# The last two expert tiles added by one-hot products, and the low-rank products of layer 1 moved into the router

**Trace summary.** The page is one execution under the profiler, slowest core; times in us unless marked ns, Lnnn a source line. Parts: engine busy times, 40 slices in busy tenths (PEclk is TensorE's granted clock), DMA queues, the critical chain, the costliest instruction groups (busy, mean ns, idle before and its releaser), DMA issues.

```text
span 594.3 us, 13562 instructions
## 1 busy us (share of the span) xinstructions
PE 558.6 (94%) x5398; PEld 355.5 (60%) x5399; DVE 301.9 (51%) x529; ACT 226.2 (38%) x360; POOL 103.5 (17%) x88
## 2 busy tenths in 40 slices
PE   8998999999999999897799999999999999879787
PEld 5765656566565656567555555555555775747574
DVE  1353454545544545437643443443442647786696
ACT  1234434334343343431143343343343036665425
POOL 0002111111021111100222122122111611623002
PEclk9999999999999999986999999999999799999889
DMA  8104051414233150002300010011010810000001
GB/s 328 83 1 186 7 199 35 168 35 169 72 131 138 64 201 2 18 14 67 105 28 28 26 35 26 26 35 35 18 26 19 233 59 3 2 2 1 0 1 67
DMA packets 11467, 40.07 MB, mean 67 GB/s; under 512 B 2089, under 2 KB 5857, under 8 KB 10161
## 3 DMA queue, kind: packets, MB, share of 16 engines
q1 hardware_dynamic: 9617, 34.71, 16.4%
q0 software_dynamic: 1824, 4.98, 2.6%
HBM read 35.23 MB, written 4.46 MB: 67 GB/s over the span
## 4 chain that ended last, share of the span: by engine, by line
PE 76%; DVE 8%; issue 7%; DMA 4%; ACT 3%; POOL 1%; SPq 0%; DVEq 0%; POOLq 0%; ACTq 0%
PE ps L654 15%; PE ps L479 9%; PE ps L549 9%; PE ps L689 8%; PE ps L302 5%; PE ps L504 4%; PE ps L493 3%; PE ps L673 3%; PE ps L529 3%; PE ps L516 2%; DVE arena L1208 2%; PE ps L286 2%; PE ps L454 2%; PE ps L294 2%; PE ps L762 2%
## 5 line engine op out<-in xcount | busy, mean ns | idle before, releaser
L654 PE MATMUL ps<-experts,arena 128*64 x304 | 97.0, 462 | 1.2 <-ACT arena L1007 1.2
L658 PE MATMUL ps<-arena 128*64 128x352 f32 x288 | 91.9, 462 | 0.0
L479 PE MATMUL ps<-hn,arena 128*128 128x480 f32 x192 | 83.8, 579 | 3.6 <-ACT arena L930 1.0
L654 PEld LDWEIGHTS ps<-experts,arena 128*64 128x64 f32 x304 | 40.0, 137 | 42.7 <-issue 37.3
L1187 DVE TENSOR_TENSOR arena<-ps,arena 128x480 f32<-128x480 f32 x32 | 19.5, 652 | 88.0 <-PE ps L493 88.0
L1650 POOL TENSOR_TENSOR arena<-arena,stat 128x960 f32<-128x960 f32 x16 | 28.8, 1800 | 186.5 <-DVE stat L1200 186.5
L479 PEld LDWEIGHTS ps<-hn,arena 128*128 128x128 f32 x192 | 34.4, 189 | 42.6 <-issue 32.9
L302 PE MATMUL ps<-mean_w 128*128 128x128 f32 x360 | 52.9, 312 | 6.9 <-ACT experts L1139 2.9
L549 PE MATMUL ps<-arena 128*128 128x480 f32 x128 | 55.7, 578 | 1.6 <-DMA arena<-w_out_dram 1.6
L302 PEld LDWEIGHTS ps<-mean_w 128*128 128x128 f32 x360 | 50.5, 225 | 9.3 <-issue 4.1
L689 PE MATMUL ps<-experts,arena 128*64 x228 | 53.2, 383 | 0.8 <-DVE arena L1349 0.8
(11 more groups left out here) (224 smaller groups left out, 884.1 us busy)
## 6 DMA issues: line engine op xcount, KB each, us to landing
experts<-experts_dram SPq DMA_DIRECT2D x8, 2176.0 KB, 9.0
arena<-w_qkv_dram SPq DMA_DIRECT2D x8, 512.0 KB, 3.6
arena<-w_out_dram SPq DMA_DIRECT2D x8, 256.0 KB, 2.6
arena<-ys SPq DMA_DIRECT2D x4, 480.0 KB, 6.8
experts<-w_up_dram SPq DMA_DIRECT2D x1, 1024.0 KB, 10.7
experts<-w_down_dram SPq DMA_DIRECT2D x1, 1024.0 KB, 12.7
arena<-x_patches_dram SPq DMA_DIRECT2D x2, 480.0 KB, 5.5
arena<-x_patches_dram SPq DMA_DIRECT2D x1, 960.0 KB, 9.1
```

The source lines that it names most:

```text
L479: mm = pe.matmul(bank(banks[n]), w_qkv[:, k, col:col + P], hn[:, k, c * GC:(c + 1) * GC, 0:GRP], start=(k == 0), stop=(k == DK - 1))
L654: mm = pe.matmul(ps[0:HALF, j, 0:FH], x_T[:, b, k, 0:HALF], experts[:, e, k * 2 * F + j * FH:k * 2 * F + (j + 1) * FH], start=(k == 0), st ...
L658: mm = pe.matmul(ps[HALF:P, j, 0:FH], x_T[:, b, k, HALF:P], up_b[:, k, j * FH:(j + 1) * FH], start=(k == 0), stop=(k == DK - 1))
```

**Old kernel.**

| what | us |
|---|---|
| median of 3 runs | 596.18 (593.88 to 598.02) |
| the profiled execution, its own time | 596.44 |
| its span in the profile | 594.3 |
| PE busy | 558.6 (94%) |
| DVE busy | 301.9 (51%) |
| ACT busy | 226.2 (38%) |
| POOL busy | 103.5 (17%) |

**Reference program.**

```python
# layer 0, experts
scores = softmax(xt @ router_w)
expert_weights, expert_idx = top_k(scores, 2)
h = gelu(einsum('td,edf->tef', xt, w1)) * einsum('td,edf->tef', xt, v1)
y = einsum('tef,efd->ted', h, w2)
out = sum(expert_weights[:, :, None] * take_along_axis(y, expert_idx[:, :, None], axis=1), axis=1) + bias
# layer 1, attention
def lora_linear(x, w, b, la, lb):
    return x @ w + b + 2.0 * (x @ la @ lb)
```

**Patch.**

`y_sb` of tiles 17 and 18 is no longer scattered. Each is split into three bf16 parts (`split_y`), and TensorE adds it to the PSUM of the turned rows by products with a one-hot matrix (`last_hot`: slot's token against `token_row`). `ys` is zeroed by a DMA at the start of the kernel. The loads of `ys` wait for 17 scatters and for the up products of tile 17. The low-rank products, with the identity product of the weight in the same PSUM group, run inside the router, in place of `keep_warm` matmuls, and ScalarE copies the sums back. Zero fills are moved and cut into smaller pieces.

```diff
@@ SyncE
+            sp.wait_ge(zeros_set, 1)
+            sp.dma_start(ys[0:TOPK * T, :].rearrange("(t p) d -> p t d", p=TT),
+                         zeros[0:TT, :].unsqueeze(1).broadcast_to([TT, TOPK * NT, D])).then_inc(ys_zeroed, 16)
...
+            sp.dma_start(lora, a["lora"]).then_inc(att1_in, 16)
+            sp.dma_start(w_att, a["w_att"]).then_inc(att1_in, 16)
+            sp.dma_start(cut(9856, 512), a["w_proj"]).then_inc(att1_in, 16)
...
+            sp.wait_ge(lora_added, 6)
+            sp.dma_start(token_row, a["token_row"]).then_inc(token_in, 16)
+            sp.dma_start(small1, a["small1"]).then_inc(small1_in, 16)
+            sp.wait_ge(last_hot_set, 2)
+            sp.wait_ge(up_done, 4 * (NSLOT - 1))
             for b in range(2):
-                sp.wait_ge(y_stored[b], 16 * ((NSLOT + 1 - b) // 2))
+                sp.wait_ge(y_stored[b], 16 * ((NSLOT - 1 - b) // 2))
@@ TensorE, router
-            keep_warm(pe, 14)
+            def fold_att(k, n):
+                pe.matmul(ps[:, 2 * k + n, 0:384], ident[:, :], w_att[:, k, n * 384:(n + 1) * 384],
+                          start=True, stop=False)
+                pe.matmul(ps[:, 2 * k + n, 0:384], lora_att_a[:, k * P:(k + 1) * P],
+                          lora_att_b[:, n * 384:(n + 1) * 384], start=False, stop=True).then_inc(lora_done, 1)
...
+            fold_att(0, 0)
+            fold_att(0, 1)
+            fold_att(1, 0)
+            keep_warm(pe, 2)
...
-            keep_warm(pe, 8)
+            fold_att(1, 1)
+            fold_proj(0)
+            fold_proj(1)
@@ TensorE, behind the last expert tile
-            pe.wait_ge(att1_in, 48)
-            for k in range(DK):
-                for n in range(2):
-                    pe.matmul(ps[:, 2 * k + n, 0:384], lora_att_a[:, k * P:(k + 1) * P],
-                              lora_att_b[:, n * 384:(n + 1) * 384], start=True, stop=True)
-                mm = pe.matmul(bank(4 + k, D), lora_proj_a[:, k * P:(k + 1) * P], lora_proj_b, start=True, stop=True)
-            mm.then_inc(lora_done, 1)
-            keep_warm(pe, 16)
-            pe.wait_ge(lora_added, 1)
-            for t in range(NT):
-                if t == 4:
-                    keep_warm(pe, 8)
-                pe.wait_ge(y_mixed, t + 1)
-                for m in range(DK):
-                    mm = pe.transpose(ps[:, 2 * (t // 4) + m, (t % 4) * TT:(t % 4 + 1) * TT],
-                                      y_got[0:TT, 0, t, m * P:(m + 1) * P], ident[0:TT, 0:TT])
-                mm.then_inc(y_turned, 1)
+            def add_last(c, n, w):
+                rows = HALF if n else P
+                pe.wait_ge(y_split, 3 * n + w + 1)
+                for m in range(DK):
+                    mm = pe.matmul(bank(2 * c + m), y_parts[n][0:rows, w, m * P:(m + 1) * P],
+                                   last_hot[0:rows, n, c * TC:(c + 1) * TC], start=(n == 0 and w == 0),
+                                   stop=(n == 1 and w == 2), skip_group_check=True)
+                return mm
+            def add_rows(c):
+                pe.wait_ge(hid_set, 2 * NSLOT)
+                add_last(c, 0, 0)
+                pe.wait_ge(y_mixed, 4 * c + 4)
+                for m in range(DK):
+                    for t in range(4 * c, 4 * c + 4):
+                        pe.matmul(ps[:, 2 * c + m, (t % 4) * TT:(t % 4 + 1) * TT], y_got[0:TT, 0, t, m * P:(m + 1) * P],
+                                  ident[0:TT, 0:TT], start=False, stop=False, skip_group_check=True)
+                add_last(c, 0, 1)
+                add_last(c, 0, 2)
+                add_last(c, 1, 0)
+                add_last(c, 1, 1)
+                add_last(c, 1, 2).then_inc(y_turned, 1)
+            for c in range(NC):
+                add_rows(c)
@@ ScalarE
+            act.wait_ge(att1_in, 48)
+            act.activation(lora_att_a, lora_att_a, ACT.Copy, scale=LORA_SCALE).then_inc(lora_scaled, 1)
+            act.activation(lora_proj_a, lora_proj_a, ACT.Copy, scale=LORA_SCALE).then_inc(lora_scaled, 1)
             act.wait_ge(route_step, LOGITS_LESS)
...
+            for i in range(4):
+                k, n = i // 2, i % 2
+                act.wait_ge(lora_done, i + 1)
+                act.activation(w_att[:, k, n * 384:(n + 1) * 384], ps[:, i, 0:384], ACT.Copy).then_inc(lora_added, 1)
...
+            act.wait_ge(down_done, NSLOT)
+            for n in range(4):
+                act.activation(v1B_flat[:, n * 1024:(n + 1) * 1024].rearrange("p (r d) -> p r d", d=D),
+                               zeros[:, :].unsqueeze(1).broadcast_to([P, 4, D]), ACT.Copy).then_inc(v_zeroed, 1)
@@ VectorE
+            def split_y(n, b):
+                rest, parts = y_sb[:, b, :], y_parts[n]
+                dve.wait_ge(x_turned, NSLOT)
+                dve.wait_ge(hid_turned, 2 * NSLOT - 2 + 2 * n)
+                dve.wait_ge(y_copied, NSLOT - 1 + n)
+                dve.tensor_copy(parts[:, 0, :], rest).then_inc(y_split, 1)
+                dve.wait_ge(y_split, 3 * n + 1)
+                dve.tensor_tensor(rest, rest, parts[:, 0, :], ALU.subtract).then_inc(y_left, 1)
+                dve.wait_ge(y_left, n + 1)
+                dve.tensor_copy(parts[:, 1, :], rest).then_inc(y_split, 1)
+                dve.wait_ge(y_split, 3 * n + 2)
+                dve.tensor_tensor(parts[:, 2, :], rest, parts[:, 1, :], ALU.subtract).then_inc(y_split, 1)
+            def mix(c):
+                dve.wait_ge(got[c], 16 * TOPK)
+                for t in range(4 * c, 4 * c + 4):
+                    row = y_got[0:TT, 0, t, :]
+                    dve.tensor_tensor(row, row, y_got[0:TT, 1, t, :], ALU.add).then_inc(y_mixed, 1)
             expert_tile(NSLOT // 2, 0, at=3)
+            split_y(0, 1)
             copy_turned(NSLOT - 1, 0)
+            mix(0)
             copy_y(NSLOT // 2, 0)
-            dve.wait_ge(lora_done, 1)
...
+            split_y(1, 0)
             dve.wait_ge(small1_in, 16)
             dve.wait_ge(down_done, NSLOT)
             dve.memset(hn[:, :, :, GRP:GP], 0.0)
+            mix(1)
...
+            for c in range(NC):
+                add_moe(c)
@@ GpSimd
             store_rows(NSLOT - 3)
-            store_rows(NSLOT - 2)
-            store_rows(NSLOT - 1)
             pool.wait_ge(down_done, NSLOT)
-            pool.memset(q1, 0.0).then_inc(lay_zeroed, 1)
-            pool.memset(v1B, 0.0).then_inc(lay_zeroed, 1)
-            pool.memset(blocks1[0], 0.0).then_inc(lay_zeroed, 1)
+            pool.memset(q1_sets[:, :, :, :, S:16], 0.0).then_inc(lay_zeroed, 1)
+            for n in range(4):
+                pool.memset(blocks1_parts[0][:, n * 512:(n + 1) * 512], 0.0).then_inc(lay_zeroed, 1)
```

More of the change, by code:

```diff
@@ L146, in build @@
         gate_left = cut(5664, 16)[0:TT]
-        before_b = cut(10880, TT // 2).bitcast(BF16)[0:TT]
+        before_b = cut(10400, TT // 2).bitcast(BF16)[0:TT]
+        last_hot = sb("last_hot", [P, 2, T], BF16)
+        zeros = sb("zeros", [P, D])
+        token_row = cut(9344, T)
+        y_parts = [cut(2048, 384).bitcast(BF16).rearrange("p (w d) -> p w d", w=3),
+                   cut(3400, 384).bitcast(BF16).rearrange("p (w d) -> p w d", w=3)]
         row_in = sb("row_in", [P, NSLOT], U32)
@@ L169, in build @@
         w_proj = cut(0, 512).rearrange("p (k n) -> p k n", k=DK)
-        lora_att_a, lora_att_b = arena[0:LORA, 512:768], arena[0:LORA, 768:1536]
-        lora_proj_a, lora_proj_b = arena[0:LORA, 1536:1792], arena[0:LORA, 1792:2048]
-        small1 = cut(12160, 37)
+        w_proj_raw = cut(9856, 512).rearrange("p (k n) -> p k n", k=DK)
+        lora = cut(8256, 1536)[0:LORA]
+        lora_att_a, lora_att_b = lora[:, 0:256], lora[:, 256:1024]
+        lora_proj_a, lora_proj_b = lora[:, 1024:1280], lora[:, 1280:1536]
+        small1 = cut(12160, 39)
         b_qk, b_proj, b_up, b_down = small1[:, 0:4], small1[:, 4:6], small1[:, 6:14], small1[:, 14:16]
         kv_scale, kv_zero, quarter, mask1 = small1[:, 16:17], small1[:, 17:18], small1[:, 18:22], small1[:, 22:37]
+        half = small1[:, 37:39]
         wide = experts[:, :, :].rearrange("p e n -> p (e n)")
@@ L185, in build @@
         v1B = lay(15744, 4096).rearrange("p (g n d) -> p g n d", g=NG, n=NH1 // 2)
+        v1B_flat = lay(15744, 4096)
         sc1 = lay(19840, 1920).rearrange("p (u n k) -> p u n k", u=NU, k=S)
@@ L199, in build @@
         b_v, b_v_levels = cut(2816, 256), cut(3072, 256)
-        inv_scale, q_scale, minus_zero = cut(3328, 1), cut(3329, 1), cut(3330, 1)
-        b_q, b_k = cut(3331, 2), cut(3333, 2)
+        inv_scale, minus_zero, q_scale = cut(3328, 1), cut(3330, 1), cut(3344, 2)
+        b_q, b_k = cut(3346, 4).rearrange("p (f r) -> p f r", f=DK), cut(3333, 2)
         mask1_b = cut(3336, 8).bitcast(BF16)[:, 0:S]
@@ L244, in build @@
         late_zeroed = sem("late_zeroed")
+        zeros_set, ys_zeroed, token_in, last_hot_set = (
+            sem("zeros_set"), sem("ys_zeroed"), sem("token_in"), sem("last_hot_set"))
+        y_left = sem("y_left")
```

(82 more changed lines are left out.)

**Predicted.** The prediction took a serial chain through DRAM to bound the kernel where the change acts. From an end gain of 6.5 to 8.6 us, against 1 to 4 for the clock, it took 7: 589.2 us, range 585.5 to 593.0.

**Outcome.** The kernel now needs 0.63% more time.

| | before | with the change |
|---|---|---|
| median of 15 runs, us | 596.42 (591.79 to 600.26) | 600.67 (596.34 to 602.92) |
| ratio of the runs, 95% interval | | 1.0063 (1.0035 to 1.0090), slower by 0.6% |
| the profiled execution, us; its span | 596.44; 594.3 | 599.91; 598.1 |

Two stretches moved against each other. This is the timeline of the kernel with the change around its end, to be read against the earlier trace rows.

What follows compares the result with a forecast made beforehand.

Steps and rivals of the forecast that it cites:

- The end gains 6.5 to 8.6 us, less something for the clock: Behind the expert loop: second half of `h` ready near 468 to 470 us against 476.6, a gain of 6.5 to 8.6.
- The terms that the forecast lists behind the last down product: From 460.2 us: copy 0.5, split 1.1, adds 1.43, constants about 1, turns about 1.2, ten products 2 to 4, bias adds 1.34.
- the second split: Behind the last down product, after the copy: splitting the last tile into bf16 parts, put at 1.1 us.
- The first split: `split_y` of tile 17: four small VectorE operations ahead of the copy the last down product waits for, about 0.9 us.
- The fall of the clock to 0.50 behind the last tile may stay, and take 1 to 4 us back: Behind the last tile, warming matmuls gone: the clock's fall may lie under the products and norm, costing 1 to 4 us.
- In the router the low-rank products stand in place of warming matmuls, in waits of TensorE for VectorE, and cost nothing: In the router: low-rank products, not on the chain before, fill TensorE's waits for VectorE at no cost.
- The strongest way to a slower kernel: Norm and projection at half clock, split delaying the last down product further: about 598 us; chance of slower 0.04.

**Why the prediction was wrong.**

**The main cause.** The low-rank work that the change moved into the router holds up the start of the experts, because TensorE runs there at half of its clock (granted 0.50). From the router's counting product to the first expert product it took 15.4 us before and 22.6 with the change, 7.2 of the 11.4 us by which the kernel's end starts later. With those products alone taken out it took 15.4 us and the kernel 0.988 of the time before; with them alone put into the kernel before it took 22.5 us and the kernel 1.012 of that time; with the whole change in place and 27 more warming matmuls ahead of the products the clock stood at 1.00 there, it took 15.3 us and the kernel 0.988.

Step by step:

- *The end gains 6.5 to 8.6 us, less something for the clock.* The mechanism was right: the loads of `ys` were off the chain. From the gated copy of tile 17 to the finished `h` the profile has 15.8 us in place of 21.6, a gain of 5.8. The terms that the forecast lists behind the last down product add up to 8.6 to 10.6 us, so that its own sum puts `h` at 468.8 to 470.8 and the gain at 5.8 to 7.8; the 6.5 to 8.6 were added up wrongly. Measured, that stretch took 10.2 us (471.94 to 482.16), with 2.2 us for the second split (472.46 to 474.67), not 1.1. The first split, put at 0.9 us with no row behind it, took 1.5 (467.00 to 468.53). With the new end alone, and the low-rank work left out, the kernel took 0.986 of the time before (0.980 to 0.992).
- *The fall of the clock to 0.50 behind the last tile may stay, and take 1 to 4 us back.* It did not come. The granted clock of the changed kernel was 1.00 throughout that end:

```profile
455.00:460.00 5.00, 5.00 (x34) 2.81 (x34) 1.80 (x3) 0.85 (x2) 0.94 (x1) 1.00 0.00 0
460.00:465.00 5.00, 5.00 (x30) 3.08 (x30) 1.53 (x4) 2.54 (x3) 0.04 (x1) 1.00 0.46 130
465.00:470.00 5.00, 2.98 (x23) 2.01 (x20) 3.38 (x11) 2.08 (x3) 0.00 (x0) 1.00 1.01 239
```

- *In the router the low-rank products stand in place of warming matmuls, in waits of TensorE for VectorE, and cost nothing.* This is the step that failed: they cost 7.2 us on the chain. The wait is real, but it has a length: before, from the end of the counting product (276.8) to the rows that the slot product needs (283.1), 6.3 us. The 14 warming matmuls took 5.4 us of it. What took their place are six products of about 1.57 us (three low-rank products, each with the identity product of its weight) and two warming matmuls, 10.5 us in all, and VectorE waited 4.0 us for the slot product behind them. The other 3.2 of the 7.2 us were lost behind that: six more of these products ahead of the second slot product, and then ten warming matmuls that took 4.04 us in place of 2.48, with a granted clock of 0.50 from 298 to 300. At the full clock, 0.83 us each in the kernel with 27 more warming matmuls, the six take 5.0 and fit. The profile before held what was needed: the clock was 0.50 from 274 to 280, just where the work was put, and 28 passes of the warming matmuls (0.19 us each) took 5.41 us there against 2.48 us for 20 (0.12 each) a few us later. I looked at the clock behind the last tile and not here.
- *The strongest way to a slower kernel: the clock at half through the norm and projection behind the end, about 598 us.* The kernel did come out slower, but by the router and not by this way; the clock stood at 1.00 there.

TensorE's clock has two levels in these rows, 1.2 and 2.4 GHz (granted 0.50 and 1.00), and in the changed kernel the low one sets in at about 263 us, behind a wait of 1.47 us for ScalarE. The same wait stands in the kernel before, where the clock was 0.50 from about 264 to 267 and then 1.00 again, and in the kernel with the new end alone, where it stayed at 1.00 until about 269; so the wait alone does not account for the fall. In the changed kernel TensorE then waited again (2.80 of 6 us busy at 274 to 280), and the next 12 us of solid work went by at 0.50. The Trainium skill, "TensorE: Matmul & The Clock Gate", Part 1, says that the engine is throttled by default and that activity lifts this. The run with 27 more warming matmuls agrees: it stood at 1.00 from 274 to 288 where the changed kernel stood at 0.50. The 12 us of solid work show that activity alone did not lift it there.

The account of the profiles before and after the change: 0.4 us ahead of the router, 3.8 from there to the counting product, 7.2 from it to the experts, minus 5.8 at the end, minus 1.8 behind it: 3.8 us in all, the difference of the spans of 598.1 and 594.3. The 1.8 are put down to no part of the change (from `h` to the end it is 117.7 us before, 115.9 with the change, and 116.0 to 117.5 in three other kernels with the same end). Of the 3.8 ahead of the counting product most is the clock's: the product with the logits, the same work in both, took 6.42 us in place of 3.49. That product was slow too (6.42 us) in two other kernels that load the low-rank weights early, one with the low-rank products and one without, and quick (3.43 us) in the kernel that has only the new end and no early loads, and in the one with 27 more warming matmuls, which does load early. Whether the loads have a part in that fall, or only where the work lies in time, is open: the kernel with the early loads and without the products took 590.92 us and the one without either 589.99, a difference of 0.9 us, less than the intervals can tell. No run leaves the low-rank products behind the last tile beside the new end, so what the move itself could gain is not shown.

**What to carry to other kernels.**

Work moved into an engine's idle time is priced twice: by the length of the wait that it must fit into, and by the speed at which the engine runs there. For TensorE read the granted clock of that very window before moving anything: in this router it was 0.50, and products of 0.83 us at the full clock took 1.57. A few warming matmuls ahead of such work can be tried with it: here 27 of them brought the changed kernel from a ratio of 1.006 to one of 0.988. Two good-looking halves of one change should be timed apart; here the new end alone was worth about 8 us, the move alone cost about 7, and both together made the kernel 0.6% slower, which is within what the intervals of the two allow.

**What was not expected of the hardware.**

TensorE can be busy all the time, by the profile's count, and stay at half of its clock: in the changed kernel, from 268 to 274 us it was busy 6.00 of 6.00 us, and from 280 to 292 us 12.00 of 12.00, with the granted clock at 0.50 in each of those windows. Being busy did not bring the clock back at once; in the run with the warming matmuls it was back at 1.00 before the same work began, and stayed there.
